# One-hot blocks of the first edge loop built by one broadcast comparison instead of four

### What does this kernel compute?

```python
def _L0_gnn_ref(x, edge_src, edge_dst, edge_val, weight):
    msgs = x[edge_src] * edge_val[:, None]
    agg = jax.ops.segment_sum(msgs, edge_dst, num_segments=x.shape[0])
    return agg @ weight

edge_index = jnp.stack([src, dst])
x = x + _L0_gnn_ref(_layernorm(x, axis=-1), src, dst, edge_weight, L0_gnn_weight)
x = x + _L0_ffn_ref(_layernorm(x, axis=-1)[None], ...)[0]
x = x + _L1_gnn_ref(_layernorm(x, axis=-1), L1_gnn_W, L1_gnn_W_root, L1_gnn_bias, edge_index, edge_type_8)
x = x + _L1_ffn_ref(_layernorm(x, axis=-1)[None], ...)[0]
```

### Which lines change?

In layer 0 the four scalar_tensor_tensor operations of a group, each of which compared iota with one column of targets and multiplied the result by a matrix of ones kept in PSUM, become a single tensor_tensor that compares iota, repeated four times, with four columns of targets, each repeated 128 times. The copy of the ones into PSUM ahead of the loop goes away. Layer 1 is as it was.

```diff
             def one_hot(g, rel, slot, inverse_counts, ps):
                 dve.drain()
-                if layer == 1:
-                    inverse_counts()
+                if layer == 0:
+                    return nc.vector.tensor_tensor(
+                        S[:, slot, :, :], iota[:, :].unsqueeze(1).to_broadcast([P, 4, P]),
+                        rel(0, 4).unsqueeze(2).to_broadcast([P, 4, P]), ALU.is_equal)
+
+                inverse_counts()
                 for j in range(4):
                     last = nc.vector.scalar_tensor_tensor(
                         out=S[:, slot, j, :], in0=iota[:, :], scalar=rel(j, 1),
-                        in1=(bank[7][:, 0:P], ps[:, j * P:(j + 1) * P])[layer], op0=ALU.is_equal, op1=ALU.mult)
+                        in1=ps[:, j * P:(j + 1) * P], op0=ALU.is_equal, op1=ALU.mult)
                 return last
...
             v.memset(acc[:, :, :], 0.0)
-            v.tensor_copy(bank[7][:, 0:P], ones[:, :])
             dve.reg_mov(extra_dve, 0)
```

### What does the profiler show before the change?

One profiled execution on the slowest core, in us unless ns is written; L12 is line 12 of the kernel. 1 busy time (PEld: TensorE's weight loads), 2 busy tenths in 40 slices (PEclk: granted clock), 3 DMA queues, 4 the chain that ended last, 5 costly groups with the idle time before them and its releaser, 6 DMA issues.

```text
span 5612.1 us, 69377 instructions
## 1 busy us (share of the span) xinstructions
PE 3747.0 (67%) x14536; PEld 2717.9 (48%) x14537; DVE 2101.7 (37%) x6950; ACT 1461.3 (26%) x3485; POOL 3210.5 (57%) x3403
## 2 busy tenths in 40 slices
PE   0166665666666565999997666666666666658994
PEld 0144444444444443666665444444444444447884
DVE  5044444444444443322232444444444443440022
ACT  0144444444444443222221111111100000102331
POOL 3177777777777773000002777777777777774023
PEclk9687878777888777999999787777777877779997
DMA  7133333333333333111112333333333333337785
GB/s 260 70 103 105 105 105 105 105 105 105 105 104 105 104 105 84 60 61 73 61 67 93 110 110 110 110 109 110 109 107 109 110 110 110 109 107 262 240 273 190
DMA packets 319314, 656.94 MB, mean 117 GB/s; under 512 B 69804, under 2 KB 162478, under 8 KB 318999
## 3 DMA queue, kind: packets, MB, share of 16 engines
q0 software_dynamic: 160720, 440.09, 27.2%
q1 hardware_dynamic: 158530, 216.10, 11.5%
HBM read 557.81 MB, written 114.63 MB: 120 GB/s over the span
## 4 chain that ended last, share of the span: by engine, by line
POOL 34%; PE 33%; issue 15%; DVE 5%; DVEq 4%; DMA 4%; another core or an unknown queue 2%; ACT 2%; POOLq 1%; ACTq 0%; SPq 0%
POOL G L256 33%; PE bank L350 10%; PE bank L840 6%; PE bank L928 4%; PE bank L915 4%; PE bank L824 3%; PE bank L813 3%; DMA G<-table,idx_slot 3%; PE bank L771 1%; PE bank L759 1%; DVE S L288 1%; POOL xbuf L463 1%; POOL G L476 1%; PE bank L846 1%
## 5 line engine op out<-in xcount | busy, mean ns | idle before, releaser
L256 POOL DMA_INDIRECT G<-table,idx_slot x3136 | 2972.4, 948 | 1143.9 <-issue 984.2
L350 PE MATMUL bank<-G,S 128*128 128x264 f32 (+1 forms) x7040 | 2209.8, 471 | 1505.2 <-DVE S L288 784.1
L350 PEld LDWEIGHTS bank<-G,S 128*128 128x128 f32 x7040 | 1566.1, 233 | 2024.1 <-issue 1522.5
L288 DVE SCALAR_TENSOR_TENSOR S<-iota,dst_rel,bank 128x128 f32<-128x128 f32 x3136 | 880.5, 343 | 315.2 <-issue 285.8
L301 DVE TENSOR_TENSOR acc<-acc,bank 128x264 f32 (+1 forms) x880 | 374.2, 425 | 1564.4 <-PE bank L350 1526.8
L275 ACT ACTIVATE G<-G,w_e 128x256 f32<-128x256 f32 x1568 | 666.5, 496 | 0.0
L449 POOL TENSOR_TENSOR ln_rs<-ln_ve,minus_half 128x2 f32<-128x2 f32 x50 | 34.9, 698 | 805.3 <-DVE ln_ve L1166 805.3
L272 ACT COPY idx_slot<-idx 128x4 int32 x392 | 73.4, 193 | 1538.2 <-DMA G<-table,idx_slot 1525.0
L840 PE MATMUL bank<-Wrel,hnT 128*128 128x512 f32 x800 | 351.6, 592 | 0.7 <-ACT hnT L672 0.7
L272 ACT COPY idx_slot<-src_i 128x4 int32 x392 | 74.3, 190 | 867.0 <-DMA G<-table,idx_slot 866.4
L344 PE MATMUL bank<-inv_room,qh 24*128 x1760 | 190.7, 242 | 89.1 <-issue 89.1
(11 more groups left out here) (204 smaller groups left out, 2345.1 us busy)
## 6 DMA issues: line engine op xcount, KB each, us to landing
table<-Y SPq DMA_DIRECT2D x200, 256.0 KB, 2.1
G<-table,idx_slot POOLq DMA_INDIRECT x3136, 2.8
wx<-in_W SPq DMA_DIRECT2D x65, 512.0 KB, 5.8
G<-in_W SPq DMA_DIRECT2D x63, 512.0 KB, 6.8
G<-xbuf SPq DMA_DIRECT2D x63, 256.0 KB, 6.3
ybuf<-S SPq DMA_DIRECT2D x63, 256.0 KB, 6.1
qh<-hot_dram SPq DMA_DIRECT2D x588, 16.0 KB
G<-in_b SPq DMA_DIRECT2D x63, 128.0 KB, 4.8
```

Source lines behind the costliest of these rows:

```text
L256: pool.indirect_dma_start(G[:, k, j, 0:D], None, table[:, :], bass.IndirectOffsetOnAxis(ap=idx_slot[:, k, j:j + 1], axis=0),).then_inc(gat ...
L288: last = nc.vector.scalar_tensor_tensor(out=S[:, slot, j, :], in0=iota[:, :], scalar=rel(j, 1), in1=(bank[7][:, 0:P], ps[:, j * P:(j + 1) ...
L350: last = pe.matmul(ps[:, 0:width], S[:, slot, j, :], G[:, k, j, 0:width], start=(j == 0), stop=(j == 3))
```

### How long did it take before?

| what | value |
|---|---|
| median of 3 runs | 5611.69 us (5608.86 to 5613.96) |
| the profiled execution's own time | 5613.96 us |
| its span in the trace | 5612.1 us |
| TensorE (PE) busy | 3747.0 us, 67% |
| VectorE (DVE) busy | 2101.7 us, 37% |
| ScalarE (ACT) busy | 1461.3 us, 26% |
| GpSimd (POOL) busy | 3210.5 us, 57% |
| first edge loop | about 140 to 2180 us of the span |
| second edge loop | about 3050 to 5050 us |

### What happened to the run time?

Change in run time: +0.6%.

The changed kernel takes 5646.48 us (median of 4 runs, 5642.42 to 5647.23) against 5611.98 us, a ratio of 1.006 with a 95% interval of 1.0043 to 1.0078: slower by 34.5 us.

A forecast was written before the change was run, and what follows sets the result against it. The prediction took GpSimd's gathers, one every 1.25 us, to bound the first edge loop. To 5611.98 us it added 55 for held gathers (63 less some for phase) and subtracted 2 for the fill: 5665 us, range 5622 to 5730.

The forecast's parts named there:

- VectorE's saved time would buy nothing: First edge loop: VectorE gives back 190 us over 437 one-hots, off the path, because GpSimd sets the pace.
- The 2 us that the prediction hoped to get back while the loop fills: Fill of the first edge loop before 480 us: VectorE's shorter work might return some 2 us.
- The length of the new operation: First-loop one-hot: one 512-element operation of about 0.68 us replaces four of 342 ns, 1.12 us for the four.
- The mechanism, read off a neighbour: First-loop gathers: each needs a shared port about 0.12 us after its start and waits until VectorE's two-SBUF-input operation ends.
- How often a one-hot would hold a gather: First loop: 48% of cases, held 0.3 us on average, 0.14 us per one-hot, 63 us for 437.
- unequal phases: First loop: one-hots locked to gathers may fall just past the port moment, taking 8 us off the 63.
- The way out that it named: First loop: a broadcast tensor_tensor lets gathers through, about 5609 us; chances 0.04 for faster, 0.12 for no change.

### Why was the prediction right, and where a term of it was off?

The prediction put the kernel at 5665 us, slower by 53; it measured 5646.48, slower by 34.5, inside its range of 5622 to 5730.

**The main cause.** GpSimd's gathers set the pace of the first edge loop, and the new one-hot delays them. It is a VectorE operation of 0.69 us with both inputs in SBUF, and a gather that starts at least 0.045 us after such an operation is held by it, for the time from 0.12 us after the gather's start to the end of the operation. In the trace 155 of the loop's gathers were held by a one-hot for 39.9 us in all, all gathers together take 3008.6 us instead of 2972.4, and the last one of the loop starts 36.5 us late. With iota moved to PSUM and the operation otherwise the same, at the same 692 ns, the holds vanish and the kernel takes 5603.66 us where the kernel before, timed beside it, takes 5607.05. The Trainium skill, page "SBUF — State Buffer", section "Who interferes with whom", states the rule: a VectorE instruction with two SBUF inputs contends with a GpSimd instruction that reads SBUF, because its second input comes through the read interface that they share. By that rule, the trace agrees (39.9 us of holds with two SBUF inputs, none beside a one-hot with one). The same section says that an early probe did not see a tensor_tensor stall a transfer that GpSimd issues; the indirect gathers here are stalled by one, for up to 0.52 us, and the measurement decides.

**That VectorE's saved time would buy nothing: right.** VectorE is busy for 194 us less. TensorE's wait for the one-hots fell from 350 to 84 us, but its wait for gathered rows rose from 253 to 529 us. The run with iota in PSUM has the same faster one-hots without the holds and is within 0.1% of the kernel before. The 2 us that the prediction hoped to get back while the loop fills can't be told from nothing.

**The length of the new operation: right.** It was put at 0.68 us from a 32-element and a 264-element operation of VectorE, and it is 0.695.

**The mechanism, read off a neighbour: right for how long a gather is held, incomplete for which gathers are.** Before the change some 16 gathers were lengthened by a rarer operation with two SBUF inputs, the sum at the end of each step. From two of these the prediction read that a gather reaches the shared port 0.12 us after its start and waits for the end of the operation; the lengths of the 155 new holds follow that to 0.02 us. But an operation that is running at that moment holds the gather only if it began at least 0.045 us before the gather. Where it began later, 83 times, the gather was not held, and in 29 of these cases the one-hot itself was lengthened.

**How often a one-hot would hold a gather: too high, and the term that was mis-sized.** The prediction reckoned that an operation of which 0.6 us counts covers a gather's moment, one in 1.25 us, in 48% of cases and holds it 0.30 us: 0.14 us for each of 437 one-hots, 63 us, less 8 for unequal phases. Measured are 155 holds by the loop's 440 one-hots, which is 35%, and 0.26 us each: 0.09 us per one-hot, 39.9 us. Two things make up the gap. First, less of the operation's length counts than 0.6 us: of its 0.69 us the last 0.12 do not hold a gather, and neither does an operation that begins less than 0.045 us before the gather, which leaves 0.53 us. At even phases that covers a gather in 0.53/1.25 = 42% of cases and holds it 0.26 us, 49 us for 440 one-hots. This is the mis-sized term, 63 us that should have been 49. Second, the phases are not even: of 383 one-hots after 480 us, 94 begin in the first 0.2 us of a gather, where they do no harm, and at even phases it would be 383 x 0.2/1.25 = 61. This takes the 49 down to the measured 39.9. The prediction named this correction and gave it 8 us; it comes to 9. Why the phases fall so is not shown: one-hots follow products that follow gathers, and a held gather shifts those behind it, but no run varied the phase. The holds come to 5 us more than the 34.5 us of slower time: the last gather of the loop is 36.5 us late, and what lies behind it took some 5 us less in the profiled execution, for reasons that were not traced.

**The way out that it named: wrong, as it judged.** It would have been 5609 us if a tensor_tensor let gathers through, as the 32-element ones seemed to. Those are harmless because they are short: of their 0.19 us the last 0.12 do not count, nor does one that begins less than 0.045 us before the gather, and in the changed kernel none held a gather for more than 0.02 us. The cost goes with length. With the same comparison cut into four operations of 0.29 us, the holds sum to 10.1 us instead of 39.9 and the kernel takes 5614.66 us, 8 us over the kernel before. With the four multiply-compare operations of the kernel before and only their ones moved from PSUM to SBUF, it takes 5619.29 us, 12 us over the kernel before.

### What carries over to other kernels?

Before making VectorE's work shorter, see which engine sets the pace there, and, if that is GpSimd, count the SBUF inputs of the new operation: an operand in PSUM that looks like a detour may be what keeps the two engines apart. When the operation must read two SBUF tensors, what it costs GpSimd is the share of gathers that it meets times the rest of its length, so several short operations cost less than one long one; and how long a gather will be held can be read before the change from any gather in the trace that is longer than the median, and from what VectorE was doing beside it. How often it will happen is the less certain factor: it depends on which of the two engines starts first and on how their starts are spaced.

### What did the runs show of the hardware that was not expected?

- Back-to-back VectorE operations with two SBUF inputs do not keep GpSimd out as one long one does: where four of them filled 1.14 us, no gather exceeded 1.22 us, against 1.46 us beside a single one of 0.69 us.
- The wait goes both ways. When the gather comes first, it keeps its 0.95 us and the one-hot with two SBUF inputs is lengthened, from 0.69 to at most 0.77 us (29 of 440). With iota in PSUM no one-hot was longer than 0.693 us.
- The records of four back-to-back multiply-compare operations overlap: 4 x 0.348 = 1.39 us of records in 1.14 us. With two SBUF inputs they held gathers for 12.6 us in all, four simple comparisons of 0.288 us for 10.1 us. How much of the difference is length and how much is phase was not measured.
